# Edge tiles that cross bucket borders: 784 gathers a pass in place of 832, and scatter products over spans of tile and bucket

**Profile.** The page is one execution under the profiler, slowest core; times in us unless marked ns, Lnnn a source line. Parts: engine busy times, 40 slices in busy tenths (PEclk is TensorE's granted clock), DMA queues, the critical chain, the costliest instruction groups (busy, mean ns, idle before and its releaser), DMA issues.

```text
span 3522.9 us, 42434 instructions
## 1 busy us (share of the span) xinstructions
PE 1966.3 (56%) x12273; PEld 1520.1 (43%) x12274; DVE 1994.2 (57%) x5176; ACT 1344.2 (38%) x3300; POOL 2382.1 (68%) x2455
## 2 busy tenths in 40 slices
PE   0036777774857655555555555455555555555563
PEld 0013333432434555555555554355544555555421
DVE  7848888882233444444444443467666666666634
ACT  3246666650121434343443343244333343343210
POOL 0777777777776777777777776377777777777400
PEclk9986566566977555555555555688777777887776
DMA  1000000003501222223222223233332422222293
GB/s 36 1 1 2 1 2 1 2 2 105 136 4 33 70 53 53 52 54 49 56 52 53 52 53 34 80 83 82 78 78 78 78 80 77 77 79 78 33 177 56
DMA packets 188978, 191.37 MB, mean 54 GB/s; under 512 B 80863, under 2 KB 160587, under 8 KB 188239
## 3 DMA queue, kind: packets, MB, share of 16 engines
q1 hardware_dynamic: 110243, 104.96, 12.5%
q0 software_dynamic: 78496, 83.60, 11.5%
HBM read 161.27 MB, written 27.09 MB: 53 GB/s over the span
## 4 chain that ended last, share of the span: by engine, by line
POOL 60%; issue 22%; DVE 9%; SPq 2%; DMA 2%; PE 2%; DVEq 1%; ACT 0%; ACTq 0%; PEldq 0%; POOLq 0%
POOL gx L1457 38%; POOL sorted_edges L254 22%; DVE part_prod L1545 2%; DVE acc L1528 2%; SPq L1937 2%; DMA gx<-gather_table,gidx_s 1%; DVE prod L1555 1%; DMA adj_again<-adj_saved 1%; DVE runs L392 1%; DVEq L1520 0%; PE psum L1870 0%; DVE picked L361 0%; DVEq L1528 0%; DVE rank L401 0%; PE psum L1859 0%
## 5 line engine op out<-in xcount | busy, mean ns | idle before, releaser
L1457 POOL DMA_INDIRECT gx<-gather_table,gidx_s x1664 | 1604.5, 964 | 573.3 <-issue 501.9
L1572 PE MATMUL psum<-rel_parts,oh_t 128*128 128x96 bf16 (+1 forms) x4992 | 558.4, 287 | 899.9 <-DVE part_prod L1545 453.1
L254 POOL DMA_INDIRECT sorted_edges<-rec,row_i x784 | 775.6, 989 | 354.0 <-issue 259.4
L1491 ACT ACTIVATE sq_s<-cst,lo_s 128x125 f32<-128x125 f32 x1664 | 527.0, 387 | 1196.6 <-PE psum L1587 1193.7
L1572 PEld LDWEIGHTS psum<-rel_parts,oh_t 128*128 128x128 bf16 x4992 | 452.4, 127 | 979.3 <-issue 486.2
L1528 DVE TENSOR_TENSOR acc<-acc,psum 125x64 f32 (+1 forms) x1664 | 420.3, 253 | 548.4 <-issue 253.0
L1587 PE MATMUL psum<-prod,oh_s 128*125 128x64 f32 (+1 forms) x3328 | 688.3, 375 | 23.0 <-DVE prod L1555 23.0
L1545 DVE TENSOR_TENSOR part_prod<-gx,psum 128x256 f32<-128x256 f32 (+1 forms) x832 | 424.0, 551 | 407.4 <-DMA gx<-gather_table,gidx_s 388.9
L1587 PEld LDWEIGHTS psum<-prod,oh_s 128*125 128x125 f32 x3328 | 642.3, 288 | 24.9 <-issue 23.9
L649 PE MATMUL psum<-oh_dst,oh_src 128*125 128x500 bf16 x784 | 412.6, 600 | 150.0 <-DVE oh_dst L605 134.6
L616 DVE TENSOR_TENSOR adj<-adj,psum 125x500 f32 x392 | 260.7, 665 | 77.6 <-issue 76.3
(11 more groups left out here) (329 smaller groups left out, 1032.5 us busy)
## 6 DMA issues: line engine op xcount, KB each, us to landing
tb<-sorted_types SPq DMA_DIRECT2D x416, 128.0 KB, 3.0
gx<-gather_table,gidx_s POOLq DMA_INDIRECT x1664, 2.5
adj_saved<-adj SPq DMA_DIRECT2D x1, 17171.9 KB
adj_again<-adj_saved SPq DMA_DIRECT2D x6, 2734.4 KB
sorted_edges<-rec,row_i POOLq DMA_INDIRECT x784
gather_table<-scaled SPq DMA_DIRECT2D x12, 224.0 KB
adj_saved<-adj SPq DMA_DIRECT2D x1, 1993.2 KB
adj_again<-adj_saved SPq DMA_DIRECT2D x6, 317.4 KB
```

The source lines that it names most:

```text
L254: nc.gpsimd.indirect_dma_start(rec_d[c // HC], bass.IndirectOffsetOnAxis(ap=row_i[:, c:c + 1], axis=0), rec[:, c, :], None).then_inc(sent. ...
L1457: nc.gpsimd.indirect_dma_start(gx[g % DEEP][:, k, :], None, table_d[d], bass.IndirectOffsetOnAxis(ap=gidx_s[:, t:t + 1], axis=0),).then_in ...
L1491: sq = nc.scalar.activation(sq_s[:, k, :], iota[:, 0:LO], ACT.Square, bias=lo_s[:, t:t + 1], scale=-1.0)
L1572: mm = nc.tensor.matmul(ps_rel[g % RELS_KEPT][:, k * RS:k * RS + W], oh_t[g % (AHEAD + 1)][:, k * P:(k + 1) * P], rel_parts[:, s, :], star ...
```

**Old kernel.**

| what | value |
|---|---|
| median of 3 runs (lowest, highest) | 3529.82 us (3528.31, 3530.1) |
| span of the profiled execution | 3522.9 us |
| busy: POOL, DVE, PE, ACT | 2382.1, 1994.2, 1966.3, 1344.2 us |
| indirect gathers of both passes | 1664 |
| indirect record writes of the sort | 784 |
| first pass, first to last gather | 1143.0 to 2193.3 us |
| second pass, first to last gather | 2251.7 to 3310.5 us |

**Reference program.**

```python
def direction(idx, etype, W):            # once for the first 50000 edges, once for the rest
    row, col = (idx[0], idx[1])          # row = src of the edge, col = its dst
    norm = compute_norm(row, col, n)     # dinv[row] * dinv[col]
    m = ccorr(x[col], rel_full[etype]) @ W
    m = m * norm[:, None]
    return jax.ops.segment_sum(m, row, num_segments=n)
out = (in_res + out_res + loop_res) * (1.0 / 3.0) + bias      # then batch norm and tanh
```

**Patch.** Records are packed without rounding: slot = rank, so tiles cross bucket borders. A half has 392 tiles, a pass 784 gathers in 196 groups. What is summed by source is now a span, a pair of tile and bucket: a half has room for 416 spans (`HS`), 832 in all (`SPANS`, 208 groups), as many as there were tiles. The inputs give 415 spans for each half. A one-hot column of a span takes only the edges of its bucket (the others get a number outside 0 to 124).

Since two spans can read the same tile, the products read `prod`, now a ring of 64 tiles (`KEPT`), at a place from a register. PE loads sixteen of them for every four span groups. `spans_with(g)` says which span groups run with tile group g: the same number in the first half of a pass, two each at groups 98 to 103, then number g + 6, and at the last group, 195, the seven span groups 201 to 207.

`make_spans` (new, called once, in the first layer after its loads) works out the tables of spans: tile, bucket and source of each. It runs while POOL already gathers.

```diff
-HT = 416
+HT = 392
+HS = 416
+SPANS = 2 * HS
+SPAN_GROUPS = SPANS // GROUP
+KEPT = 64
...
-                        link(v.scalar_tensor_tensor(lo, mask[:], float(LO), key[:], ALU.mult, ALU.add))
...
-                        link(v.tensor_scalar(rec[:, at, 3], key[:, at], float(h * BLOCKS), None, ALU.add))
+                        link(v.memset(rec[:, at, 3], 0))
                     link(v.tensor_copy(rec[:, :, 2], typ_i[:]))
+                    link(v.tensor_copy(rec[:, :, 0], src_i[:]))
...
+        OH_S = 8
+        def spans_with(g):
+            lead = (HS - HT) // GROUP
+            past_half = g - GROUPS // 2
+            if past_half < 0:
+                return range(g, g + 1)
+            if past_half < lead:
+                return range(g + past_half, g + past_half + 2)
+            return range(g + lead, g + lead + 1) if g < GROUPS - 1 else range(g + lead, SPAN_GROUPS)
...
-                oh_s = [sb(f"oh_s{u}", [P, GROUP, LO], F32, c) for u in range(4)]
+                oh_s = [sb(f"oh_s{u}", [P, GROUP, LO], F32, c) for u in range(OH_S)]
-                prod = [sb(f"prod{u}", [P, GROUP, d], F32, c) for u in range(BEHIND + 1)]
+                prod = sb("prod", [P, KEPT * d], F32, c)
...
                                 link(v.tensor_tensor(to, to, ps_out[g % (BEHIND + 1)][:, k * d:(k + 1) * d], ALU.add))
+                            dve.sem_inc(sums_added.sem, 1)
...
-                                    dve.wait_ge(group_done.sem, g - early + 1 + group_done.base)
+                                    dve.wait_ge(group_done.sem, spans_with(g - early).stop + group_done.base)
...
                             if g >= BEHIND:
-                                if (g - BEHIND) % MANY == 0:
-                                    buckets = load_buckets((g - BEHIND) * GROUP)
-                                add_group(g - BEHIND, buckets)
+                                for j in spans_with(g - BEHIND):
+                                    if j % MANY == 0:
+                                        buckets = load_buckets(j * GROUP)
+                                    add_group(j, buckets)
...
+                        def load_tiles(g):
+                            of = regs[g // MANY % 2]
+                            pe.load(of, tile_r[0:1, g * GROUP:(g + MANY) * GROUP])
+                            return [pe.snap(r, min_val=0, max_val=KEPT - 1) for r in of]
                         for g in range(GROUPS):
                             if g + early < GROUPS:
                                 relations(g + early)
-                            pe.wait_ge(oh_s_made.sem, g + 1 + oh_s_made.base)
                             pe.wait_ge(prod_done.sem, g + 1 + prod_done.base)
-                            for k in range(GROUP):
-                                mm = nc.tensor.matmul(ps_out[g % (BEHIND + 1)][:, k * d:(k + 1) * d], oh_s[g % 4][:, k, :],
-                                                      prod[g % (BEHIND + 1)][:, k, :], start=True, stop=True)
-                            mm.then_inc(group_done.sem, 1)
+                            for j in spans_with(g):
+                                if j % MANY == 0:
+                                    tiles = load_tiles(j)
+                                pe.wait_ge(oh_s_made.sem, j + 1 + oh_s_made.base)
+                                if j > BEHIND:
+                                    pe.wait_ge(sums_added.sem, j - BEHIND + sums_added.base)
+                                for k in range(GROUP):
+                                    mm = nc.tensor.matmul(ps_out[j % (BEHIND + 1)][:, k * d:(k + 1) * d], oh_s[j % OH_S][:, k, :],
+                                                          prod[:, bass.ds(tiles[j % MANY * GROUP + k] * d, d)], start=True, stop=True)
+                                mm.then_inc(group_done.sem, 1)
...
+        def make_spans(src_s, span_no, lo_s, bucket_r, tile_r):
...
+                    @block.tensor
+                    def _(pe):
+                        for h in range(2):
+                            for c_ in range(NCH):
+                                mm = nc.tensor.transpose(psum[0:CH, (6 + h) * BANK + c_ * P:(6 + h) * BANK + (c_ + 1) * P],
+                                                         src_s[:, h * HT + c_ * CH:h * HT + (c_ + 1) * CH], ident)
...
+                            for c_ in range(NCH):
+                                mm = nc.tensor.matmul(psum[:, (4 + h) * BANK:(4 + h) * BANK + HS], src_t[:, h * NCH + c_, :],
+                                                      select[:, h * NCH + c_, :], start=(c_ == 0), stop=(c_ == NCH - 1))
...
+                        for h in range(2):
+                            link(v.tensor_tensor(tile_of[:, h, :], span_no[:], psum[:, h * BANK:h * BANK + HS], ALU.subtract))
+                            for c_ in range(NCH):
+                                link(v.tensor_scalar(select[:, h * NCH + c_, :], tile_of[0:CH, h, :], float(-CH * c_), part[0:CH, :],
+                                                     ALU.add, ALU.is_equal))
...
```

More of the change, by code:

```diff
@@ L36 @@
 RELS = 100
-CH = 104
+CH = 98
 NCH = HT // CH
@@ L67 @@
 assert P < NW <= 2 * P and WC <= BANK
-assert HALF // P + BLOCKS <= HT and 0 < LAST <= HC
+assert HALF <= HT * P and -(-HALF // P) + BLOCKS <= HS and 0 < LAST <= HC and HS % GROUP == 0
+assert SPANS - TILES <= KEPT - 3 * GROUP and (HS - HT) % GROUP == 0 and HT % GROUP == 0
 def dft(d):
@@ L100, in constants @@
     c[:, -1] = (q + P) * WIN
-    out = {"const_small": c}
+    out = {"const_small": c, "const_spans": np.tile(np.arange(HS, dtype=np.float32), (P, 1))}
     for d in (64, 128):
@@ L1440, in gnn_stack @@
         rel_done, mult_done, prod_done = signal("rel_done"), signal("mult_done"), signal("prod_done")
-        group_done, squared = signal("group_done"), signal("squared")
+        group_done, squared, sums_added = signal("group_done"), signal("squared"), signal("sums_added")
         AHEAD = 3
@@ L1482, in _ @@
                     def _(act):
-                        for g in range(GROUPS):
-                            if g >= 4:
-                                act.wait_ge(group_done.sem, g - 3 + group_done.base)
+                        for g in range(SPAN_GROUPS):
+                            if g >= OH_S:
+                                act.wait_ge(group_done.sem, g - OH_S + 1 + group_done.base)
                             if g >= 1:
@@ L1519, in load_buckets @@
                         def load_buckets(first):
-                            dve.load(regs, bucket_r[0:1, GROUP + first:GROUP + first + MANY * GROUP])
+                            dve.load(regs, bucket_r[0:1, first:first + MANY * GROUP])
                             return [dve.snap(r, min_val=0, max_val=BUCKETS - 1) for r in regs]
@@ L1579, in _ @@
                         mm.then_inc(rel_done.sem, 1)
+                        regs = [[pe.alloc_register(f"tile{d}_{u}_{k}") for k in range(MANY * GROUP)] for u in range(2)]
+                        def load_tiles(g):
+                            of = regs[g // MANY % 2]
+                            pe.load(of, tile_r[0:1, g * GROUP:(g + MANY) * GROUP])
+                            return [pe.snap(r, min_val=0, max_val=KEPT - 1) for r in of]
                         for g in range(GROUPS):
@@ L1762, in comp_layer @@
                          + also)
+                if loaded is not None:
+                    loaded()
                 relm, inv, fwd_t = dftc[:, d:d + W], dftc[:, d + W:2 * d + W], dftc[:, 2 * d + W:]
@@ L1911, in gnn_stack @@
                 comp_layer(c2, 1, D, 2 * D, x_t[:], fwd1[:], rel[:], y1_t, norm1, rel2[:], turned_nodes,
-                           [(rel[:], a["L2_gnn_init_rel"]), (fwd2[:], a["const_dft128"][:, 0:2 * D])])
+                           [(rel[:], a["L2_gnn_init_rel"]), (fwd2[:], a["const_dft128"][:, 0:2 * D]),
+                            (span_no[:], a["const_spans"])], lambda: make_spans(src_s, span_no, lo_s, bucket_r, tile_r))
             with ExitStack() as c2:
```

133 lines of the change are left out of this document (110 added, 23 removed).

**After the run.** The edit saved 1.7% of the run time.

The changed kernel takes 3468.68 us (median of 4 runs, 3468.4 to 3471.91), the kernel before 3529.07 us beside it (4 runs, 3523.2 to 3530.1). The ratio is 0.9834, 95% interval 0.982 to 0.9848: 60 us faster where 106 us were forecast. The profiled execution has a span of 3466.6 us, 56.3 us less than before. The other 4 us are in the profile of the kernel before: in every other execution with a known span the time lies 1.8 us above the span, so with a span of 3522.9 us that profile is of an execution some 5 us faster than the median. The 6.9 us between them are no property of the kernel to carry over.

What follows compares the result with a forecast made beforehand. POOL's gathers were taken to bound both passes. Terms -121.9 - 10.6 + 26.3 - 0.9 = -107.1 us took the median 3529.8 to 3423, with 1 us for semaphore steps 3424; range 3408 to 3440 (0.69).

Steps and rivals of the forecast that it cites:

- Gathers: Both passes: 48 gathers a pass are gone, at 1.264 and 1.274 us each; -121.9 us in all.
- Last landing: End of each pass: DVE can use the last gather after 3.0 us, before 8.6 and 8.0; -10.6 us.
- Tails: Behind each pass's last prod: DVE has ten groups of sums and two loads, before four and one; +26.3 us.
- PE in the loop: Both passes: PE's register loads, register instructions and wait for sums_added stay hidden; price 0.
- The last is free: PE's wait for sums_added costs nothing, as DVE has added group j - 4 before, except in the doubled groups.
- The middle: Groups 98 to 103: six more span groups, about 14 us of DVE, won back afterwards; nothing on the path.
- make_spans: Layer one: takes 23 us, hidden within 44 us of cover; first products move from 1179.15 to about 1202.
- Sort: DVE ahead of the first record write: a 1.90 us operation goes, a 1.04 us copy comes; -0.9 us.
- half clock: Rival: granted clock 0.50 through the second pass, PE needs 1010 us; 3467 us, chance 0.16 with partly PE-bound second pass.
- partly PE-bound second pass: Rival: PE bounds part of the second pass; 3440 to 3475 us, chance 0.16 together with half clock.
- register address: Rival: register-addressed products by source hold up PE in both passes; 3581 us at the far end, chance 0.09.
- Gathers got no dearer: Rival: POOL's mean gather time rises; 3440 us at +0.01 us, chance 0.04 together with late span tables.

Runs made afterwards that it cites:

- e3_both: Changed kernel without DVE's separate increment after the sums and with PE's register load moved behind the previous four span groups' products: 3435.03 us, ratio 0.9745.
- after: The changed kernel itself, with no further edit, against the kernel before: 3468.68 us, ratio 0.9834.
- b0_inc_only: Kernel before, with one edit: DVE increments a semaphore that nobody waits for after each group's sums. 3525.47 us, ratio 0.9987.
- e1_no_inc: Changed kernel without DVE's separate increment after a span group's sums; PE waits for the count each sum already gives. 3452.72 us, ratio 0.9782.
- e2_load_early: Changed kernel with PE's load of sixteen tile registers moved behind the last products of the four span groups before: 3434.23 us, ratio 0.9738.
- e4_fixed_place: Changed kernel with products by source reading prod at a fixed place; output wrong, no tile register loads on PE in the trace. 3436.5 us, ratio 0.9739.

**Why the prediction was right and wrong.**

*Gathers.* Right: 1568 gathers, 985.5 us from first to last start in the first pass and 985.2 in the second, so 1.258 us each and POOL's part 64.8 us shorter in the first pass, for 60.7: the means of 1.264 and 1.274 were taken on unchanged and are a little lower. The first pass comes out at the forecast because this makes up for the sort and the tail: +2.0 - 64.8 - 5.1 + 13.6 = -54.3 us. That it meets -54.6 so closely is luck, for three of the four terms were off by 1 to 4 us.

*Last landing.* Right in the first pass, 3.5 us for 3.0. In the second the term had no meaning, since DVE was 51 us behind.

*Tails.* Forecast +12.6 and +13.7. From the end of the last `prod` (2134.85 + 0.42, 3234.63 + 0.69) to the end of the last sum it is 23.4 and 26.2 us, where the kernel before had 9.8 and 10.3: +13.6 and +15.9. Seven idle pieces of 0.25 us in each are the increment, 3.5 us in all, for which the prediction had put 1 us on its sum; the rest is the sums and two loads.

*PE in the loop, "Price: 0".* This step failed, in the second pass. The load itself was sized well: 3.79 us for 3.59, and the Trainium skill's figure in "Runtime: NRT & Kernel Launch", section "Instruction fetch mechanics", about 200 ns a register, stands beside 3.79 / 16 = 0.237 here. The register instruction was 0.046 us for 0.057. What was wrong is the reasoning about cover, "DVE has work for its 3.6 us". It summed PE's work over a pass and compared it with POOL's, 707 us against 999, and for the load it counted DVE's work without following the wait. From the `prod` of group g (over at 2333.08) DVE has 5.7 us until it wants group g + 2; PE has the rest of the relation products, the load and the products by source at the lower clock, 6.8 us. The difference is the 1.06 us. The number for that was in the earlier trace rows: products of 1.96 us after a stretch of idle PE, not of half that. The prediction even quoted that group, and then priced the products by the mean clock of 0.82.

*"The last is free."* The wait on PE was free. Its other half, the increment on DVE, was not looked at in the loop: three visible pieces of 0.24 us in a period of 18.1 us, with the load's 1.06 together the 20.0 that were seen. DVE's gain on POOL in the second pass, 0.57 us a group, was all that paid for the late start at 2231.5 us, and both additions fed on it: at 5.0 us a group DVE had 0.03 us left on POOL's 5.03.

*The middle.* "Nothing on the path" held only while DVE was level with POOL. Here it never was, so the doubled groups counted in full, and they were mis-sized too. From group 98 to 110 DVE took 86.5 us where twelve groups at 5.0 us are 60, so 26 us for the forecast's 14. Five waits for PE, 11.7 us together, are in it, of which this is the first:

```profile
2738.63 1.29 DVE L1560 TENSOR_TENSOR part_prod<-gx,psum 128x512 f32<-128x512 f32 x2 [2.41 <-PE psum L1615]
```

The 48 us by which the last product came later than forecast are so in about equal parts the late start that was not won back and the middle. Gathers that were 12 us shorter than forecast in this pass (985.2 us for 783 x 1.274 = 997.5) bring them down to the 36 that were missing. In `e3_both` the middle costs as much (24.6 us of lateness), and all of it is won back, as the prediction said.

*make_spans.* Right: the first products moved from 1179.15 to 1202.2 us, forecast 1202, inside the cover.

*Sort.* Forecast -0.9 us; the first gather started 2.0 us later (1145.1 for 1143.0). It is within what separates kernels with the same sort: in the profiles of the nine kernels with the change the first gather starts between 1143.0 and 1146.8.

*Rivals.* The half clock came in part (0.71 from 2276 to 2475 for 0.82). The time fell within 2 us of its 3467, but not by its mechanism: PE's products never filled the pass, and the chain of DVE and PE set it. That the number agrees is luck. A "partly PE-bound second pass", which the prediction named beside it with 0.16 for both, comes nearer, but no price was worked out for it. The register address cost nothing. Gathers got no dearer.

*Behind the passes.* The 13 us behind the second pass, 12 of them the reload (111.60 us for 99.29), were in no term, and their cause stays open.

**What to carry to other kernels.**

An instruction that an engine never waits for, but which takes 4 us of its queue, belongs where that engine already waits: look for the idle piece in its timeline and put it there, not ahead of the work that another engine is waiting for. To price a thing as hidden, don't compare sums over the pass; follow one period from the event to the wait that comes back to the same engine, with the durations that products have right after a pause. And where a kernel catches up on an early delay with a small surplus per step, every small addition to the step is paid out of that surplus and then in full.

**What the runs showed of the hardware.**

- A semaphore increment as an instruction of its own on DVE behind a sum leaves 0.24 us idle ahead of the next product, with or without a waiter (`after`, `b0_inc_only`); an increment attached to the sum itself leaves none (`e1_no_inc`).
- A register load of sixteen values takes 3.79 us on PE and holds the products behind it; the register instruction ahead of a product is 0.046 us, and two of them besides, of 0.15 us, follow the load.
- The same fourteen transfers from device memory took 99 to 105 us to issue in three kernels without the change and 110 to 117 in the nine with it, one profile each. Neither the sizes of the internal tables nor the new input explains it.
- The products behind an idle piece of 5.2 us on PE lasted double (2.07 and 1.96 us for 1.06), whether the mean granted clock of the stretch was 0.73 or 0.80.
- A product whose address comes from a register ran no slower in the loop: 145.0 us for thirty groups with it, 145.2 without (`e2_load_early`, `e4_fixed_place`).
